# Expert blocks of 256 rows with the weight stationary in the first product

## What was changed

A step of phase B now takes 256 consecutive rows of one expert's list instead of two blocks of 128 rows of an expert each. The number of steps is 71 instead of 68. In the first product the expert's weight is the stationary operand and the transposed rows are the moving one, so that the product comes out with the hidden dimension on the partitions, as the second product needs it; the transposes of the gelu output are gone. The weight that a step needs is first copied to a fixed tile, the high half by ScalarE and the low half by VectorE, which read the expert's number into a register for it. The low half of HT is taken from HB in SBUF instead of from PSUM. The copy of the scatter's row numbers (`goal`) is moved behind the eviction of the second product, and the next load of rows waits for that copy. One DMA loads the 256 rows. The pad rows behind each list are 256 instead of 128.

```diff
+BR = 2 * P
+CAP = TOKENS + BR
-BLOCKS = TOPK * TILES + E
-PAIRS = BLOCKS // 2
+PAIRS = (TOPK * TOKENS + E * (BR - 1)) // BR
...
 SyncE, phase_b
-                    sp.dma_start(lists[bass.ds(end, P), :], fill[e * P:(e + 1) * P, :]).then_inc(s_tail, 16)
+                    sp.dma_start(lists[bass.ds(end, BR), :], fill[e * BR:(e + 1) * BR, :]).then_inc(s_tail, 16)
...
-                    atleast(sp, s_bl, n + (p0 - 3) if not isinstance(n, int) or n >= 4 else 0)
-                    for blk in range(2):
-                        row = sp.value_load(table[0:1, bass.ds(n * 2 + blk, 1)], min_val=0,
-                                            max_val=E * CAP + (E - 1) * P)
-                        sp.dma_start(XB[:, slot, blk, :], lists[bass.ds(row, P), :]).then_inc(s_xb[slot], 16)
+                    atleast(sp, s_goal, n + (p0 - 3) if not isinstance(n, int) or n >= 4 else 0)
+                    row = sp.value_load(table[0:1, bass.ds(n, 1)], min_val=0, max_val=E * CAP + SPARE - BR)
+                    sp.dma_start(XB[:, slot, :, :],
+                                 lists[bass.ds(row, BR), :].rearrange("(b p) r -> p b r", p=P)).then_inc(s_xb[slot], 16)
 ScalarE, phase_b
-                    if inside(s - 1, PAIRS):
-                        act.wait_ge(s_hT, s + p0)
-                        copy(HT["h"][:, 1 - par].rearrange("p k b t -> p (k b t)"),
-                             bank[:, 4 + 1 - par, :]).then_inc(s_hh, 1)
                     if inside(s + 1, PAIRS):
                         act.wait_ge(s_bps, s + (p0 + 2))
                         copy(XBT["h"][:, 1 - par].rearrange("p k b t -> p (k b t)"),
                              bank[:, 1 - par, :]).then_inc(s_bh, 1)
+                        e = act.value_load(table[0:1, bass.ds(s + (PAIRS + 1), 1)], min_val=0, max_val=E - 1)
+                        atleast(act, s_mm1, s + p0)
+                        copy(W1["h"][:, 1 - par], EW[1, "h"][:].rearrange("p (e n) -> p e n", e=E)[:, bass.ds(e, 1), :]
+                             .rearrange("p a n -> p (a n)")).then_inc(s_w1h, 1)
                     if inside(s, PAIRS):
                         act.wait_ge(s_mm1, s + (p0 + 1))
-                        act.activation(HB[:, par].rearrange("p b n -> p (b n)"), bank[:, 2 + par, :],
-                                       ACT.Gelu).then_inc(s_gelu, 1)
+                        atleast(act, s_hl, s + (p0 - 1))
+                        act.activation(HB[:, par], bank[:, 2 + par, :], ACT.Gelu).then_inc(s_gelu, 1)
+                        act.wait_ge(s_gelu, s + (p0 + 1))
+                        atleast(act, s_yps, s + (p0 - 1))
+                        copy(HT["h"][:, par].rearrange("p m t -> p (m t)"), HB[:, par]).then_inc(s_hh, 1)
 TensorE, phase_b
-                        pe.wait_ge(s_gelu, s + p0)
-                        atleast(pe, s_hl, s + (p0 - 2))
-                        for k in range(KD):
-                            for blk in range(2):
-                                ins = pe.transpose(bank[:, 5 - par, (2 * k + blk) * P:(2 * k + blk + 1) * P],
-                                                   HB[:, 1 - par, blk, k * P:(k + 1) * P], ident)
-                        ins.then_inc(s_hT, 1)
...
+                        pe.wait_ge(s_w1h, s + (p0 + 1))
+                        pe.wait_ge(s_w1l, s + (p0 + 1))
                         atleast(pe, s_gelu, s + (p0 - 1))
-                        for blk in range(2):
+                        for m in range(KD):
                             for k in range(KD):
-                                ins = three(bank[:, 2 + par, blk * HR:(blk + 1) * HR],
-                                            lambda h: XBT[h][:, par, k, blk, :],
-                                            lambda h: expert(1, h, at[blk], k), k == 0, k == KD - 1)
+                                ins = three(bank[:, 2 + par, m * BR:(m + 1) * BR],
+                                            lambda h: W1[h][:, par, k * HR + m * P:k * HR + (m + 1) * P],
+                                            lambda h: XBT[h][:, par, k].rearrange("p b t -> p (b t)"),
+                                            k == 0, k == KD - 1)
...
 VectorE, phase_b
                 def step(s, u, q):
                     par = u % 2
                     flat = "p k b t -> p (k b t)"
-                    if inside(s - 1, PAIRS):
-                        dve.wait_ge(s_hh, s + p0)
-                        low(HT["l"][:, 1 - par].rearrange(flat), bank[:, 5 - par, :],
-                            HT["h"][:, 1 - par].rearrange(flat)).then_inc(s_hl, 1)
                     if inside(s + 1, PAIRS):
-                        slot = (u + 1) % 4
-                        turn = q if u < 3 else q + 1
-                        atleast(dve, s_ysc[slot], turn * 32 + YW * layer)
                         dve.wait_ge(s_bh, s + (p0 + 2))
-                        dve.tensor_copy(goal[:, slot, :], XB[:, slot, :, D].bitcast(I32))
                         low(XBT["l"][:, 1 - par].rearrange(flat), bank[:, 1 - par, :],
                             XBT["h"][:, 1 - par].rearrange(flat)).then_inc(s_bl, 1)
+                        e = dve.value_load(table[0:1, bass.ds(s + (PAIRS + 1), 1)], min_val=0, max_val=E - 1)
+                        atleast(dve, s_mm1, s + p0)
+                        dve.tensor_copy(W1["l"][:, 1 - par], EW[1, "l"][:].rearrange("p (e n) -> p e n", e=E)
+                                        [:, bass.ds(e, 1), :].rearrange("p a n -> p (a n)")).then_inc(s_w1l, 1)
+                    if inside(s, PAIRS):
+                        dve.wait_ge(s_hh, s + (p0 + 1))
+                        low(HT["l"][:, par].rearrange("p m t -> p (m t)"), HB[:, par],
+                            HT["h"][:, par].rearrange("p m t -> p (m t)")).then_inc(s_hl, 1)
                     if inside(s - 1, PAIRS):
                         slot = (u + 3) % 4
                         dve.wait_ge(s_yps, s + p0)
                         dve.tensor_copy(YB[:, slot].rearrange("p b d -> p (b d)"), bank[:, 7 - par, :]).then_inc(s_yok, 1)
+                    if inside(s + 1, PAIRS):
+                        slot = (u + 1) % 4
+                        turn = q if u < 3 else q + 1
+                        atleast(dve, s_ysc[slot], turn * 32 + YW[slot] * layer)
+                        dve.tensor_copy(goal[:, slot, :], XB[:, slot, :, D].bitcast(I32)).then_inc(s_goal, 1)
```

More of the change, by code:

```diff
@@ L42 @@
 HR = 256
-CAP = TOKENS + P
+BR = 2 * P
+CAP = TOKENS + BR
 ROW = D + 8
-BLOCKS = TOPK * TILES + E
-PAIRS = BLOCKS // 2
+PAIRS = (TOPK * TOKENS + E * (BR - 1)) // BR
+FULL = TOKENS // BR
+SPARE = E * BR
+TURNS = [(PAIRS - i + 3) // 4 for i in range(4)]
 LN_EPS, FFT_EPS, GATE_EPS = 1e-5, 1e-8, 1e-9
@@ L68, in constants @@
     c[:, C_ONE8:C_ONE8 + E] = 1.0
-    c[:, C_THR:C_THR + TILES] = np.arange(TILES) * P
-    c[:, C_BLK:C_BLK + BLOCKS] = np.arange(BLOCKS)
+    c[:, C_THR:C_THR + FULL] = np.arange(FULL) * BR
+    c[:, C_BLK:C_BLK + PAIRS] = np.arange(PAIRS)
     n = np.arange(D)[:, None].astype(np.float64)
@@ L205, in build @@
         XBT = {h: place("b", f"xbt{h}", [P, 2, KD, 2, P], F32R) for h in "hl"}
-        HB = place("b", "hb", [P, 2, 2, HR], F32)
-        HT = {h: place("b", f"ht{h}", [P, 2, KD, 2, P], F32R) for h in "hl"}
+        HB = place("b", "hb", [P, 2, 2 * HR], F32)
+        HT = {h: place("b", f"ht{h}", [P, 2, KD, BR], F32R) for h in "hl"}
+        W1 = {h: place("b", f"w1{h}", [P, 2, KD * HR], F32R) for h in "hl"}
         YB = place("b", "yb", [P, 4, 2, D], F32)
         goal = place("b", "goal", [P, 4, 2], I32)
-        over = place("b", "over", [1, E, TILES], F32)
-        past = place("b", "past", [1, 2, BLOCKS, E], F32)
-        line = place("b", "line", [1, 6, BLOCKS], F32)
+        over = place("b", "over", [1, E, FULL], F32)
+        past = place("b", "past", [1, 2, PAIRS, E], F32)
+        line = place("b", "line", [1, 6, PAIRS], F32)
         WF = {h: place("t", f"wf{h}", [P, KD, 3, NW], F32R) for h in "hl"}
@@ L287, in build @@
         res_d = results[0:2 * TOKENS, :].rearrange("(k t p) d -> p k t d", p=P, k=2)
-        YW = PAIRS // 4 * 32
+        YW = [32 * n for n in TURNS]
         block = ctx.enter_context(nc.Block())
@@ L421, in step @@
                             in_=YB[:, slot, blk, :], in_offset=None).then_inc(s_ysc[slot], 16)
-                run_steps(pool, step, 0, 4, PAIRS, PAIRS, 4)
+                run_steps(pool, step, 0, 4, PAIRS - 3, PAIRS, 4)
             pool.wait_ge(s_small, 1)
@@ L539, in step @@
                              bank[:, 1 - par, :]).then_inc(s_bh, 1)
+                        e = act.value_load(table[0:1, bass.ds(s + (PAIRS + 1), 1)], min_val=0, max_val=E - 1)
+                        atleast(act, s_mm1, s + p0)
+                        copy(W1["h"][:, 1 - par], EW[1, "h"][:].rearrange("p (e n) -> p e n", e=E)[:, bass.ds(e, 1), :]
+                             .rearrange("p a n -> p (a n)")).then_inc(s_w1h, 1)
                     if inside(s, PAIRS):
```

(73 more changed lines are left out.)

29 lines of the change are left out of this document (14 added, 15 removed).

## The program it belongs to

```python
x = x + 0.5 * ffn(layernorm(x))          # 8192 tokens, width 256
x = x + attention(layernorm(x))          # rfft, cumsum, irfft
x = x + 0.5 * ffn(layernorm(x))

def ffn(xf):
    shared_out = silu(xf @ sw1) * (xf @ sw3) @ sw2
    s = sigmoid(xf @ router_w.T)                       # 8 experts
    topk_idx = top_k(s + router_bias, 2)
    comb = one_hot(topk_idx) * normalised s            # (n, 8)
    h = gelu(einsum('nd,edh->neh', xf, ew1))           # 256 -> 256, exact gelu
    y = einsum('neh,ehd->ned', h, ew2)                 # 256 -> 256
    return shared_out + einsum('ned,ne->nd', y, comb)
```

## Where the time went without the edit

| | |
|---|---|
| median of three runs | 2049.3 us (2047.5 to 2054.9) |
| profiled execution, its own time | 2060.4 us |
| its span | 2058.6 us |
| TensorE busy in the span | 78% |
| VectorE, ScalarE, GpSimd busy | 69%, 33%, 37% |
| scatters of phase B (`results`) | 272 of 962 ns |
| row loads of phase B (`b_xb`) | 272 of 132 KB |

### Its profile

How to read it: one execution, slowest core, us unless ns; L and a number is a source line. 1 busy time by engine, 2 the same in 40 slices (tenths; PEclk the granted TensorE clock), 3 DMA queues, 4 the chain that set the end, 5 groups by cost and what they waited for, 6 DMA issues and landing times.

```text
span 2058.6 us, 35171 instructions
## 1 busy us (share of the span) xinstructions
PE 1597.5 (78%) x9854; PEld 1381.3 (67%) x9855; DVE 1419.2 (69%) x3362; ACT 672.2 (33%) x1126; POOL 766.7 (37%) x868
## 2 busy tenths in 40 slices
PE   2899999589999466767767674489999976999940
PEld 1777777489999355555555563377777766999940
DVE  4788888545555368888898888377788763555557
ACT  3334343134444133232323131233433412444410
POOL 0444444225454223333333232044444432555420
PEclk9999999889999767776777676599999987999975
DMA  8211111144444301010101000011111114444459
GB/s 276 82 53 42 55 50 47 53 120 143 140 142 135 96 22 41 21 41 20 41 20 41 20 20 0 31 54 51 45 50 55 42 44 114 140 138 143 136 194 349
DMA packets 123782, 170.36 MB, mean 83 GB/s; under 512 B 14881, under 2 KB 105394, under 8 KB 123442
## 3 DMA queue, kind: packets, MB, share of 16 engines
q1 hardware_dynamic: 89938, 91.05, 15.5%
q0 software_dynamic: 25344, 70.29, 9.3%
q10 hardware_dynamic: 8448, 8.39, 1.2%
HBM read 91.03 MB, written 81.89 MB: 84 GB/s over the span
## 4 chain that ended last, share of the span: by engine, by line
PE 47%; DVE 18%; issue 12%; DMA 10%; POOL 7%; ACT 3%; SPq 2%; POOLq 0%; DVEq 0%; ACTq 0%
PE bank L613 14%; PE bank L614 12%; PE bank L615 12%; POOL lists L407 6%; DMA lists<-a_rows,a_slots 5%; PE bank L739 3%; PE bank L749 3%; DVE t_rn L1149 2%; DMA f_yf<-results 2%; DVE t_cum L1167 2%; ACT a_rows L503 2%; DVE a_gate_u L987 1%; PE bank L843 1%; DVE X L1230 1%; DVE t_pr L1165 1%
## 5 line engine op out<-in xcount | busy, mean ns | idle before, releaser
L418 POOL DMA_INDIRECT results<-b_yb,b_goal x272 | 261.6, 962 | 343.6 <-DVE b_yb L1090 298.4
L407 POOL DMA_INDIRECT lists<-a_rows,a_slots x256 | 259.8, 1015 | 117.5 <-issue 64.5
L613 PE MATMUL bank<-t_xah,t_wfh 128*128 128x512 f32 x192 | 115.0, 599 | 113.6 <-DVE t_xal L864 64.1
L1090 DVE COPY b_yb<-bank 128x512 f32<-128x512 f32 x136 | 94.0, 691 | 147.9 <-PE bank L615 147.9
L613 PE MATMUL bank<-a_sw2h,a_uh 128*128 128x256 f32 x512 | 155.4, 304 | 42.7 <-DVE a_xtl L864 35.7
L613 PE MATMUL bank<-ew_h,b_xbth 128*128 x544 | 166.7, 306 | 1.1 <-DVE b_xbtl L864 1.0
L613 PE MATMUL bank<-ew_h,b_hth 128*128 x544 | 155.9, 287 | 7.5 <-DVE b_htl L864 3.0
L457 ACT ACTIVATE a_uh<-a_gate_u 128x512 fp32r<-128x512 f32 x128 | 77.1, 624 | 245.9 <-PE bank L615 193.0
L614 PE MATMUL bank<-ew_l,b_xbth 128*128 x544 | 154.1, 283 | 0.0
L615 PE MATMUL bank<-ew_h,b_xbtl 128*128 x544 | 153.8, 283 | 0.0
L615 PE MATMUL bank<-ew_h,b_htl 128*128 x544 | 152.4, 280 | 0.0
(11 more groups left out here) (212 smaller groups left out, 4882.2 us busy)
## 6 DMA issues: line engine op xcount, KB each, us to landing
b_xb<-lists SPq DMA_DIRECT2D x272, 132.0 KB
t_yg<-results SPq DMA_DIRECT2D x32, 512.0 KB, 4.6
f_yf<-results SPq DMA_DIRECT2D x32, 512.0 KB, 10.9
X<-in_L_attn_x SPq DMA_DIRECT2D x16, 512.0 KB, 4.1
out<-X ACTq DMA_DIRECT2D x16, 512.0 KB, 7.1
results<-b_yb,b_goal POOLq DMA_INDIRECT x272
w_raw_ew<-in_L_ffn_ew SPq DMA_DIRECT2D x2, 2048.0 KB, 13.8
lists<-a_rows,a_slots POOLq DMA_INDIRECT x256, 2.4
```

The source lines that it names most:

```text
L407: pool.indirect_dma_start(out=lists, out_offset=bass.IndirectOffsetOnAxis(ap=slots[:, q, k, j:j + 1], axis=0), in_=rows[:, q, j, :], in_of ...
L418: pool.indirect_dma_start(out=results, out_offset=bass.IndirectOffsetOnAxis(ap=goal[:, slot, blk:blk + 1], axis=0), in_=YB[:, slot, blk, : ...
L613: pe.matmul(o, a("h"), b("h"), start=first, stop=False)
L1090: dve.tensor_copy(YB[:, slot].rearrange("p b d -> p (b d)"), bank[:, 7 - par, :]).then_inc(s_yok, 1)
```

## Expected

TensorE was taken to set the pace in the routed-expert stages: 71 x 3.25 = 231 us against 68 x 3.69 = 251, 20 us less a layer, 40 for two, minus a few for pad rows, giving 2013 us, range 2003 to 2055.

## Measured

Change in run time: -2.8%.

| | before | after |
|---|---|---|
| median | 2049.6 us (2047.5 to 2054.9, 4 runs) | 1992.7 us (1992.1 to 1996.1, 4 runs) |
| ratio | | 0.972, 95% interval 0.970 to 0.974 |
| span of the profiled execution | 2058.6 us | 1991.2 us |
| TensorE, VectorE, ScalarE, GpSimd busy | 78%, 69%, 33%, 37% | 77%, 74%, 40%, 41% |

The change takes 56.9 us off; 36 were forecast (2013 us, range 2003 to 2055).

A forecast was written before the change was run, and what follows sets the result against it.

The forecast's parts named there:

- the step of the kernel before: Routed-expert stages before the change: one pair of blocks takes 3.69 us on TensorE without gaps, 68 x 3.69 = 251 us a layer.
- The transposes: Routed-expert step on TensorE: the four transposes of the gelu output go, 0.44 us a pair, leaving 3.25 us.
- 71 steps in place of 68: Routed-expert stages: 256-row blocks need 71 steps, so TensorE's sum is 71 x 3.25 = 231 us a layer against 251.
- The pad rows: Ahead of the row loads: larger pad rows are written first, taking a few us off the gain.
- The room on the other engines: Routed-expert step of 3.25 us: ScalarE needs 2.4 us and VectorE 2.9, so both fit without much room.
- The other side: ScalarE stands still 1.26 us per expert-number read: step 4.0 us, kernel about 2115 us; chance of slower 0.18.

## Looking back

### Why the prediction came out too small

**The main cause.** The time fell by 56.9 us where the forecast had 36, because the step of the kernel before was taken too short. The forecast put phase B before at 68 x 3.69 us, from one step of the timeline, and held that TensorE's rows follow each other without a gap. Three steps in four were like that; every fourth took about 4.03 us, and the mean was 3.78 in one layer and 3.81 in the other: 253.5 and 255.0 us for 67 steps, where 3.69 makes 247.2, so 14 us of the 21 that were missed. In the long step TensorE's instruction stream was late: it had just turned its loop of four steps, it handled two expert numbers, 0.46 us for each read alone, and the second read ended 0.29 us after the data that the next product waits for were ready. With one expert number a step in place of two the kernel before took 2036.6 us against 2052.1, no step of its loop was long, and its phase B fell from 274.7 to 266.7 and from 276.4 to 267.0 us, though the data were ready no earlier and the loop turned as often. The change gives a step one expert, and so has the same effect: with its 256-row blocks alone, in the old operand roles, the loop's steps took 3.69 us too. Of the second expert's share the read and the address arithmetic that goes with it were not taken apart.

**The transposes: right.** The forecast took 0.44 us off each step and reached 3.25 us; the step after is 3.28. With the 256-row blocks alone, in the old operand roles, phase B took 277 us, and with the new roles, the weight copies and the goal copy's new place 249: 71 x 0.40 us. The small rest is the weight copies, which the forecast gave no price on TensorE: without them the step mean was 3.24 us and the kernel took 1987.2 us.

**71 steps in place of 68: right.** With the blocks alone, one expert read and the smaller table the kernel took 2054.0 us, ratio 1.002, so the three more steps and those two savings nearly cancel.

**The table: left out.** Halving its entries took 2.9 us off VectorE's chain in each layer, from 7.95 to 5.05 us, and the pad and row loads wait for it. Ahead of the stage that the change was aimed at, the forecast had looked at the pad rows alone.

**The pad rows: about half of the price.** The forecast took some 4 us off the gain for them; the stretch before the first row load grew by 0.8 and 1.3 us. A pad load took 3.3 us from issue to landing in place of 2.4, and in the first layer, where the issues took 10.1 us as before, that is all of the growth.

**The sum, again.** Phase B 25.8 + 27.8, table 2 x 2.9, pad rows -2.1: 57.3 us, against 56.9 measured. These are stages of single executions, which lie several us apart, so the fit is closer than it had to be. In phase B the 14 us of long steps are not alone: the stretch ahead of the first eviction shrank by 2.1 and 2.8 us, which varies by as much without an edit, and the new step of 3.28 in place of 3.25 and a longer end took some 5 us back.

**The room on the other engines: right, and the goal copy is what made it.** The forecast said that ScalarE and VectorE fit without much room, and that the goal copy gets two whole steps. After the change both were busy 73% to 74% of the time from 430 to 640 us, and TensorE stood still for 0.6 of these 210 us. The goal copy, which takes the scatter's row numbers out of the loaded rows, waits until an earlier scatter has landed. Put back ahead of the low half of XBT, it held VectorE for the scatter, the step grew to 3.96 us and the kernel took 2091.4 us, slower than before the change. So the other parts of the change would have lost time without this one.

**The other side: the mechanism was real, its price was not.** The forecast feared that ScalarE stands still 1.26 us for its read of the expert number. One read is hidden: without any on ScalarE and VectorE the kernel took 1997.2 us against 1996.1. With three on ScalarE the step grew to 3.45 us and the kernel took 2022.4. The forecast supposed that the 1.26 us, taken from eight reads with their DMA issues, were mostly issue. In the trace a load's issue is 0.53 us of them and the read 0.28; the rest is register instructions. Issued from two queues the eight were out in 4.8 us instead of 10.1.

### What to carry to other kernels

Take the length of a loop's step as a mean over many steps (the count of one row in a window gives it) before multiplying it, above all where the loop is unrolled: here a 0.34 us stall in every fourth step went unseen, and giving a step one expert number in place of two, which took it away, was worth 15 us. Read TensorE's stalls on the rows of its weight loads and by the distance of matmul starts, since modelled ends hide gaps of a few tenths. When an edit adds a read to see what it costs, count the reads in the trace: one whose result nothing used was not there. When a stage is shortened, look where each waiting copy stands in an engine's order: a wait that was free in a 3.78 us step cost 0.7 us in one of 3.28.

### What the runs showed of the hardware

A read of a table entry in SBUF into a register took 0.30 us in the median on TensorE's stream and 0.36 on ScalarE's, and could be hidden behind the work already handed to the array or to the engine. The Trainium skill, page "TensorE: Matmul & The Clock Gate", section "Architectural detail: the array is 16× 32×32, not 1× 128×128", gives TensorE a queue of 64 instructions. The trace agrees in so far as three steps in four of the kernel before ran both reads without a gap, and no run here measured the depth. The branch at the turn of a loop took 0.21 us on TensorE's stream, and 0.05 to 0.06 in the median on the other engines' (kernel before, 430 to 650 us).

The scatters of phase B took longer after the change, 1.12 us in the mean against 0.96, and the goal copy 0.25 against 0.17. Without the weight copies the scatters still took 1.13 us, so these copies are not the cause. In that trace (430 to 640 us) the 65 scatters that ran beside the low half of HT took 1.37 us and the other 63 took 0.96. In the kernel before, 54 of 110 ran beside it and took 0.96 like the rest. There VectorE took that half from PSUM and SBUF, after the change it takes it from two tiles in SBUF, which points to this source; but the same scatters also met the goal copy and the eviction behind it, and none of the three was varied alone. TensorE, which stood still for 0.6 us of these 210 after the change, did not wait for GpSimd.
